# A decoder's state-space stage: the skip connection of three passes computed by VectorE in place of ScalarE and GpSimd

## The edit

ScalarE no longer scales x, and GpSimd no longer adds. In passes 0 to 2 the skip connection is now formed as it was for pass 3: by `finish`, two multiply-adds of VectorE, one for each chunk of channels, which read x, D and `r` and write the output tile. VectorE issues them behind the weighting of unit 9 of the next pass. The semaphore `skipped` goes.

```diff
--- before.py
+++ after.py
@@ -1428,10 +1428,9 @@
         u, b_rows = s.sb("u", [P, RING, CH, GT]), s.sb("b_rows", [P, 2 * RING, GT])
         h, hc = (s.sb(n, [P, 2, CH, GT]) for n in ("h", "hc"))
         y, r = s.sb("y", [P, CH, GT]), s.sb("r", [P, CH, GT])
-        (b_made, c_made, b_kept, decayed, cleared, u_made, scanned, weighed, y_made, y_kept, o_made, o_kept, added,
-         skipped) = (
+        (b_made, c_made, b_kept, decayed, cleared, u_made, scanned, weighed, y_made, y_kept, o_made, o_kept, added) = (
             s.sem(n) for n in ("b_made", "c_made", "b_kept", "decayed", "cleared", "u_made", "scanned", "weighed",
-                               "y_made", "y_kept", "o_made", "o_kept", "added", "skipped"))
+                               "y_made", "y_kept", "o_made", "o_kept", "added"))
         decay = [s.ps(f"decay{k}", [P, CH, GT]) for k in range(2)]
         b_bank, c_bank = s.ps("b_bank", [P, GT]), s.ps("c_bank", [P, GT])
         y_bank = s.ps("y_bank", [P, CH, GT])
@@ -1505,11 +1504,6 @@
                     act.wait_ge(b_made, k + 1)
                     wait(act, u_made, k - 2 * RING + 1)
                     nc.scalar.activation(b_rows[:, k % (2 * RING), :], b_bank[:, :], ACT.Copy).then_inc(b_kept, 1)
-
-                def skip_x(g, c):
-                    here = slice(g * GB, g * GB + GB)
-                    nc.scalar.activation(XT[:, c, here, :], XT[:, c, here, :], ACT.Identity,
-                                         scale=skip[:, c:c + 1]).then_inc(skipped, 1)
 
                 for k in range(AHEAD - 1):
                     keep_b(k)
@@ -1528,8 +1522,6 @@
                         relu(g - 1, O_STEP.index(n - 1), b_bank)
                     if g and n == 1:
                         keep_y(g - 1)
-                    if g < NG - 1 and STATES - CH <= n:
-                        skip_x(g, n - (STATES - CH))
                 keep_y(NG - 1)
                 relu(NG - 1, 0, b_bank)
                 relu(NG - 1, 1, c_bank)
@@ -1545,13 +1537,6 @@
                         dx[:, :, GB * g:GB * g + GB, :],
                         b_rows[:, k % (2 * RING), :].rearrange("p (b t) -> p b t", b=GB).unsqueeze(1)
                         .to_broadcast([P, CH, GB, T]), ALU.mult).then_inc(u_made, 1)
-                    if g and n == FINISH:
-                        here = slice((g - 1) * GB, g * GB)
-                        pool.wait_ge(o_kept, CH * g)
-                        pool.wait_ge(skipped, CH * g)
-                        nc.gpsimd.tensor_tensor(YT[:, :, here, :], XT[:, :, here, :],
-                                                r[:, :, :].rearrange("p c (b t) -> p c b t", b=GB),
-                                                ALU.add).then_inc(added, 1)
 
             @block.vector
             def _(dve):
@@ -1585,6 +1570,8 @@
                     nc.vector.tensor_tensor(hc[:, n % 2, :, :], h[:, n % 2, :, :],
                                             c_bank[:, :].unsqueeze(1).to_broadcast([P, CH, GT]),
                                             ALU.mult).then_inc(weighed, 1)
+                    if g and n == FINISH:
+                        finish(g - 1)
                 finish(NG - 1)
```

## The computation

```python
Bm = jnp.einsum('bld,dn->bln', hidden_states, WB)
Cm = jnp.einsum('bld,dn->bln', hidden_states, WC)
...
delta = jax.nn.softplus(dt + dt_proj_bias)
def step(h, inp):
    delta_t, B_t, C_t, x_t = inp
    dA = jnp.exp(delta_t[..., None] * A)
    h = h * dA + (delta_t * x_t)[..., None] * B_t[:, None, :]
    y_t = jnp.einsum('bdn,bn->bd', h, C_t)          # 16 states n
    return (h, y_t)
...
out = jax.nn.relu(y @ out_proj_weight.T + out_proj_bias)
out = out + D * hidden_states
```

## Baseline

| | |
|---|---|
| median of three runs | 1762.76 us (1755.55 to 1763.48) |
| the profiled execution's own time | 1763.48 us |
| its span in the profile | 1761.7 us |
| PE busy | 1400.5 us, 79% of the span |
| DVE busy | 1028.9 us, 58% |
| ACT busy | 745.2 us, 42% |
| POOL busy | 707.1 us, 40% |
| the 64 scans on DVE (L1578) | 146.1 us busy, 7.2 us idle before them |
| the 64 weightings on DVE (L1585) | 78.2 us busy, 5.5 us idle before them |

### Profiler output for the unedited kernel

How to read it: one execution, slowest core, us unless ns; L and a number is a source line. 1 busy time by engine, 2 the same in 40 slices (tenths; PEclk the granted TensorE clock), 3 DMA queues, 4 the chain that set the end, 5 groups by cost and what they waited for, 6 DMA issues and landing times. The chain is left out here.

```text
span 1761.7 us, 21401 instructions
## 1 busy us (share of the span) xinstructions
PE 1400.5 (79%) x6824; PEld 1057.3 (60%) x6824; DVE 1028.9 (58%) x1516; ACT 745.2 (42%) x1622; POOL 707.1 (40%) x626
## 2 busy tenths in 40 slices
PE   3899999999996553405768888677179999999997
PEld 3788989889895221104322333267157888888886
DVE  5344444444443778787479999769955333333333
ACT  3344434444443555787455555324043333333221
POOL 2233332332310333261066776469724443434322
PEclk8999999999997786757789999979579999999999
DMA  6321122020001100000000000100110101010001
GB/s 185 79 49 25 25 49 48 0 48 0 0 0 45 42 1 0 0 0 0 13 1 1 0 1 0 48 1 1 49 49 1 49 1 49 1 49 0 0 0 48
DMA packets 38216, 42.17 MB, mean 24 GB/s; under 512 B 4880, under 2 KB 34496, under 8 KB 38016
## 3 DMA queue, kind: packets, MB, share of 16 engines
q1 hardware_dynamic: 38144, 41.30, 8.7%
HBM read 39.19 MB, written 2.10 MB: 23 GB/s over the span
## 5 line engine op out<-in xcount | busy, mean ns | idle before, releaser
L2049 POOL TENSOR_TENSOR moe_hidden_rest<-moe_hidden,moe_hidden_head 128x512 fp32r<-128x512 f32 x100 | 129.7, 1297 | 278.7 <-ACT moe_hidden_head L1990 278.7
L360 POOL TENSOR_TENSOR attn_probs<-attn_probs,attn_inverse_sums 128x512 f32<-128x512 f32 x64 | 66.7, 1042 | 352.3 <-DVE attn_inverse_sums L514 352.3
L2163 DVE TENSOR_TENSOR moe_scaled<-moe_silu,moe_value_bank 128x512 f32<-128x512 f32 x88 | 60.5, 688 | 237.5 <-PE moe_value_bank L1889 234.8
L2014 ACT ACTIVATE moe_silu<-moe_gate_bank 128x512 f32<-128x512 f32 x100 | 59.8, 598 | 302.8 <-PE moe_gate_bank L1889 302.8
L1543 POOL TENSOR_TENSOR s_u<-s_dx,s_b_rows 128x1024 f32<-128x1024 f32 x64 | 150.6, 2356 | 67.2 <-ACT s_b_rows L1507 63.1
L1578 DVE TENSOR_TENSOR_SCAN s_h<-s_decay,s_u 128x1024 f32<-128x1024 f32 x64 | 146.1, 2283 | 7.2 <-ACT s_decay L1521 7.2
L1465 PE MATMUL s_y_bank<-s_hc,all_ident 128*128 128x512 f32 x256 | 128.8, 626 | 2.5 <-ACT s_y L1497 1.5
L558 ACT ACTIVATE attn_probs<-attn_s_bank,attn_neg_max 128x128 f32<-128x128 f32 x256 | 90.6, 366 | 66.9 <-DVE attn_neg_max L507 66.9
L531 ACT ACTIVATE attn_probs_turned<-attn_t_bank 128x512 f32<-128x512 f32 x64 | 38.2, 597 | 168.2 <-PE attn_t_bank L398 168.2
L500 DVE TENSOR_SCALAR attn_keys<-attn_k_bank,attn_bk 128x512 f32<-128x512 f32 x64 | 48.0, 751 | 72.4 <-PE attn_k_bank L379 72.4
L1521 ACT ACTIVATE s_decay<-s_delta,s_a 128x508 f32<-128x508 f32 x128 | 82.4, 680 | 1.2 <-DVE s_h L1578 1.2
(11 more groups left out here) (338 smaller groups left out, 4029.8 us busy)
## 6 DMA issues: line engine op xcount, KB each, us to landing
moe_raw<-in_moe_gate SPq DMA_DIRECT2D x5, 640.0 KB, 4.0
moe_raw<-in_moe_value SPq DMA_DIRECT2D x5, 640.0 KB, 5.3
moe_raw<-in_moe_down SPq DMA_DIRECT2D x5, 640.0 KB, 7.3
all_x<-in_x SPq DMA_DIRECT2D x4, 512.0 KB, 5.7
all_y<-in_ctx SPq DMA_DIRECT2D x1, 2048.0 KB, 12.6
attn_codes<-in_L_attn_wq_codes SPq DMA_DIRECT2D x8, 256.0 KB, 2.6
attn_scales<-in_L_attn_wq_scales SPq DMA_DIRECT2D x32, 64.0 KB, 3.3
attn_codes<-in_L_attn_wk_codes SPq DMA_DIRECT2D x8, 256.0 KB, 3.9
```

Source lines behind the costliest of these rows:

```text
L360: nc.gpsimd.tensor_tensor(PR[:, j, :, :], PR[:, j, :, :], RS[:, j, :].unsqueeze(2).to_broadcast([P, GB, T]), ALU.mult).then_inc(probs_made, 1)
L2049: nc.gpsimd.tensor_tensor(HL[:, r, :], hidden[:, r, :], HH[:, r, :].bitcast(F32), ALU.subtract).then_inc(hl_made, 1)
```

## Measured

The kernel now needs 0.55% more time.

The changed kernel takes 1771.33 us (median of 10 runs), the kernel before 1762.67 us (median of 10). The ratio is 1.0055, with a 95% interval of 1.0038 to 1.0073: slower by 0.55%, where 0.25% was forecast. The 1771.33 us lie inside the forecast range of 1759 to 1772 us, near its upper end.

What follows compares the result with a forecast made beforehand. VectorE was taken to bound the state-space stage; removed GpSimd and ScalarE work returns about nothing, and three added pairs cost 3 x 1.42 = 4.3 us: 1762.8 + 4.3 = 1767.1 us, predicted as 1767 us, range 1759 to 1772.

Steps and rivals of the forecast that it cites:

- VectorE sets the pace in the stage: Second part of the state-space stage: VectorE bounds it, steps far from a projection following every 3.45 us with no gap.
- The work removed from GpSimd and ScalarE returns nothing: Three GpSimd adds (2.37 us) and six ScalarE scalings (0.71 us) ran while VectorE didn't wait; removal returns about nothing.
- Each pair costs its 1.42 us, 3 x 1.42 = 4.3 us in all: Two VectorE multiply-adds between step 9's weighting and step 10's scan, in three passes: 4.3 us, all on the path.
- No further loss behind the pair: Steps behind each added pair on VectorE: no loss counted there, only the pairs' own 4.3 us added.
- Its rival: Each pair throws engines out of step for two steps: 10.4 us more, 1773.2 us; slower by over 0.5% had chance 0.09.

## Afterwards

### Why the prediction was wrong in size

The stage is here the stretch from its first scan to the start of its last pair of multiply-adds on VectorE; the inner pairs are the three that the change puts there, one each in passes 1 to 3.

**The main cause.** The change made the kernel 0.55% slower because it put on VectorE, three times, a pair of multiply-adds that read both x and the relu from SBUF, at a place where GpSimd is at work on a product that reads SBUF. The second of the pair stood still until that product was done: the pair took 3.51 us in place of the 1.42 us that the same pair takes at the end of the stage, where GpSimd is idle. With GpSimd's product started behind the pair, by one wait more and no other edit, the pair took 1.41 us and the stage fell from 246.89 to 238.54 us (234.65 us before the change). With the product running beside the pair, but the relu replaced by an operand in PSUM (another value, so that the projected term is missing from the output), the pair took 1.40 us and the stage 238.60 us. Of the stage's 12.24 us, about 4.0 are thus the pairs' own work (3 x 1.32), 6.4 are the second multiply-add standing still (3 x (3.44 - 1.32)), and the remaining 1.9 are TensorE's clock, which fell behind the long pairs.

**VectorE sets the pace in the stage: right.** Away from the pairs, the projections and the short waits behind the pairs, the scans followed each other every 3.45 us with no gap. What was put on VectorE came on top, and the pairs found their relu ready, as forecast: the first began at 988.60 us, right behind its weighting.

**The work removed from GpSimd and ScalarE returns nothing: right.** In a kernel without that work and without the inner pairs (it leaves three passes of the output unwritten) the stage took 234.47 us, against 234.65 us before the change.

**Each pair costs its 1.42 us, 3 x 1.42 = 4.3 us in all: the step that failed.** Its duration was read from the only place where the kernel before ran it, the end of the stage, and carried to a place with another neighbour. Alone it costs 1.32 us on the path (3 x 1.32 = 4.0 us, as measured with GpSimd out of the way); beside GpSimd's product it costs 3.44 us (3 x 3.44 = 10.3 us). The trace before held two hints. It shows what GpSimd does at the very place. The scan in front of which the first pair was going to stand starts at 991.52 us, and then comes

```profile
991.81 2.35 POOL L1543 TENSOR_TENSOR s_u<-s_dx,s_b_rows 128x1024 f32<-128x1024 f32 x1 [0.75 <-ACT s_b_rows L1507]
```

0.29 us later. In the changed kernel the product begins 0.28 us behind the pair (988.88 behind 988.60). The other hint is that all that VectorE ran beside it, the scans and the weightings, read one input from PSUM (decay and C row), so that their steady 2283 and 1221 ns said nothing on an instruction with two inputs in SBUF.

The Trainium skill, "SBUF — State Buffer", section "Who interferes with whom", says that a VectorE instruction with two inputs in SBUF contends with a GpSimd instruction that reads SBUF. The Trainium skill, same page, section "SBUF: two separate sides", says that the one that starts first holds the shared pair of ports for its whole instruction while the other is blocked. The traces agree in both directions: the first of the pair, started before GpSimd's product, kept its 0.74 us, and the product took 2.67 us in place of 2.36; the second waited for the product and took 2.84 us.

**No further loss behind the pair: wrong by 2 us.** The prediction had no term for it. Its rival named a loss in the two steps behind each pair, by engines thrown out of step at the price of a projection: 3 x (1.42 + 2.06) = 10.4 us, or 1773.2 us. That is close to the measured time by luck. The two steps behind each pair took their usual 3.45 us; the loss was in the pair itself, and what came three and four steps behind it came from TensorE's clock. While VectorE stood still, TensorE had nothing to add up for 4.05 us; its granted clock fell from 1.00 to 0.50 (2.4 to 1.2 GHz), four matmuls took 3.78 us in place of 1.98, and the rows of B and C that it spreads came late, and with the B rows the decays: 0.2 us more in pass 1, 0.36 in pass 2 and 1.5 in pass 3. With TensorE kept busy by repeated matmuls and the pair as slow as ever, the clock stayed at 1.00 and the stage was 2.0 us shorter (244.90 us). With a filling that left 2.42 us without work, the clock fell and the stage stayed at 246.98 us.

**The time.** The stage grew by 12.24 us in the profiled execution. The measured 0.55% is 9.7 us, with an interval of 6.7 to 12.9 us; the growth lies inside it. Medians of 1771.33 and 1762.67 us alone give 8.7 us. Why the middle lies below 12.24 was not settled: the stretches ahead of the stage and behind it differ by up to a few us between the profiled executions. The 1771.33 us lie inside the forecast range of 1759 to 1772 us, but that is owed to its width: the ratio of 1.0055 is just beyond the 0.5% that was given a chance of 0.87, and slower than that was given 0.09. The added 4.3 us had been called about as large as the spread of the runs of before; that spread, 1755.6 to 1763.5 us, is 7.9 us.

### What to carry to other kernels

A duration is read with its neighbours: before an instruction moves to VectorE, look at whether it has two inputs in SBUF, and at what GpSimd runs at the new place. Here such an instruction stood still for the rest of GpSimd's, and this showed as busy time, in the longest of the instruction's durations (2.84 us against a median of 0.75), and not among the waits. One wait that let the short pair go first brought it back to 1.41 us. So did reading one operand from PSUM (1.40 us), though this was tried for its time alone, with another value in the relu's place.

### What the runs showed of the hardware

TensorE's clock was granted at its lower level after gaps of quite different length: after 4.05 us without work in the changed kernel (0.50 of full speed, in all three passes), and after 1.95 us in pass 1 where GpSimd waited for the pair (0.72 over the 4 us that hold the fall, and four matmuls at 3.31 us). The length of the gap alone didn't decide it: behind the same 1.95 us in passes 2 and 3 of that kernel the clock stayed at 1.00 and the four matmuls took 1.98 us. With the operand in PSUM it was alike, with gaps of 1.94 us: four matmuls took 3.46 us in pass 1 and 1.98 us in passes 2 and 3. With the gap at 0.34 us it stayed at 1.00. A fall cost nothing where TensorE caught up before VectorE needed its rows: with the pair at 1.41 us no wait of VectorE came of it, with the pair at 3.51 us, 2 us of waits did.
